# Attention's head on one Trainium2 core: input weights rounded one event later, output weights scaled on ScalarE, convolutions ahead of the last four combinations

**Trace summary.** How to read it: one execution, slowest core, us unless ns; L and a number is a source line. 1 busy time by engine, 2 the same in 40 slices (tenths; PEclk the granted TensorE clock), 3 DMA queues, 4 the chain that set the end, 5 groups by cost and what they waited for, 6 DMA issues and landing times.

```text
span 1478.0 us, 23672 instructions
## 1 busy us (share of the span) xinstructions
PE 1330.9 (90%) x7264; PEld 1156.3 (78%) x7264; DVE 903.4 (61%) x2132; ACT 691.2 (47%) x1141; POOL 961.6 (65%) x1000
## 2 busy tenths in 40 slices
PE   5798999999897489999989999896967999999993
PEld 5687888888786368888878888786756888887882
DVE  5665622364557887878878887776655522454544
ACT  2253444444444356565655565553242444444430
POOL 3577806773747587978878788730778617764746
PEclk9888999999999699999999999998988999999997
DMA  9944756786854300010000000111625657786733
GB/s 360 404 157 152 236 181 225 259 271 231 277 184 171 103 1 16 30 44 16 29 17 29 28 17 30 46 63 56 266 96 191 233 172 252 263 264 227 257 124 124
DMA packets 90242, 225.42 MB, mean 153 GB/s; under 512 B 16640, under 2 KB 28928, under 8 KB 89216
## 3 DMA queue, kind: packets, MB, share of 16 engines
q1 hardware_dynamic: 65536, 156.64, 30.1%
q0 software_dynamic: 24576, 67.14, 13.8%
HBM read 114.67 MB, written 109.05 MB: 151 GB/s over the span
## 4 chain that ended last, share of the span: by engine, by line
PE 63%; DVE 13%; issue 9%; POOL 9%; DMA 3%; ACT 2%; POOLq 0%; DVEq 0%; another core or an unknown queue 0%; ACTq 0%
PE ps L985 18%; PE ps L1014 11%; PE ps L953 6%; PE ps L1942 4%; PE ps L990 4%; PE ps L1944 4%; PE ps L1943 4%; POOL f_gbuf L454 3%; PE ps L2001 3%; POOL xg L425 3%; DVE at_xs L1741 2%; PE ps L998 2%; DMA f_gbuf<-yg,f_rows 2%; PE ps L2002 1%; PE ps L1992 1%
## 5 line engine op out<-in xcount | busy, mean ns | idle before, releaser
L425 POOL DMA_INDIRECT xg<-f_xn,f_rows x256 | 254.3, 993 | 193.4 <-DMA f_xq<-xg 81.4
L454 POOL DMA_INDIRECT f_gbuf<-yg,f_rows x256 | 271.8, 1062 | 155.6 <-DMA yg<-f_yo 79.1
L985 PE MATMUL ps<-f_wgu,f_xT 128*128 x1408 | 338.0, 384 | 0.9 <-ACT f_xT L492 0.9
L985 PEld LDWEIGHTS ps<-f_wgu,f_xT 128*128 128x128 f32 x1408 | 257.5, 193 | 29.2 <-issue 1.0
L726 DVE TENSOR_TENSOR f_h<-ps,f_sg 128x256 f32<-128x256 f32 x176 | 74.6, 424 | 243.9 <-ACT f_sg L505 243.4
L492 ACT COPY f_xT<-ps 128x512 f32<-128x512 f32 x232 | 135.7, 585 | 119.5 <-PE ps L953 108.1
L1014 PE MATMUL ps<-f_wd,f_hT 128*128 x704 | 181.3, 380 | 7.5 <-DVE f_hT L734 7.5
L505 ACT ACTIVATE f_sg<-ps 128x256 f32<-128x256 f32 x176 | 67.4, 383 | 206.4 <-PE ps L985 206.4
L1014 PEld LDWEIGHTS ps<-f_wd,f_hT 128*128 128x128 f32 x704 | 133.4, 190 | 27.6 <-issue 9.7
L752 DVE SCALAR_TENSOR_TENSOR f_xin<-f_gbuf,f_w,f_xin 128x256 f32<-128x256 f32 x256 | 128.6, 502 | 42.1 <-DMA f_gbuf<-yg,f_rows 34.7
L515 ACT COPY f_yo<-ps 128x512 f32<-128x512 f32 x176 | 103.4, 587 | 93.4 <-PE ps L1014 93.4
(11 more groups left out here) (230 smaller groups left out, 2634.7 us busy)
## 6 DMA issues: line engine op xcount, KB each, us to landing
f_xq<-xg SPq DMA_DIRECT2D x88, 512.0 KB, 4.7
yg<-f_yo SPq DMA_DIRECT2D x176, 256.0 KB, 2.6
xg<-f_gbuf SPq DMA_DIRECT2D x32, 512.0 KB, 11.3
f_wgu<-in_gate_up SPq DMA_DIRECT2D x4, 1280.0 KB, 13.9
f_xin<-in_x SPq DMA_DIRECT2D x8, 512.0 KB, 7.0
xg<-f_xn,f_rows POOLq DMA_INDIRECT x256
f_gbuf<-yg,f_rows POOLq DMA_INDIRECT x256, 3.9
x<-f_xin SPq DMA_DIRECT2D x8, 512.0 KB, 4.3
```

The costliest lines, as they stand in the source:

```text
L425: G.indirect_dma_start(xg[g], bass.IndirectOffsetOnAxis(ap=rows[g][:, b, k:k + 1], axis=0), xn[:, SUB * TILE0[g] + b, :], None, bounds_che ...
L454: G.indirect_dma_start(gbuf[:, n % GBUF, k, :], None, yg[g], bass.IndirectOffsetOnAxis(ap=rows[g][:, b, k:k + 1], axis=0), bounds_check=2 ...
L985: last = T.matmul(gu_ps[:, j % 2, s * 2 * P:(s + 1) * 2 * P], x_of(k, s, d), weight(wgu[:, :, d, :], experts[s]), start=(d == 0), stop=(d ...
```

**Old kernel.**

| what | value |
|---|---|
| time, median of three runs | 1476.64 us |
| the profiled execution's own time | 1480.07 us |
| its span | 1478.0 us |
| PE, DVE, ACT, POOL busy | 90%, 61%, 47%, 65% of the span |
| PE, DVE, ACT, POOL busy, 460 to 480 us | 17.19, 19.14, 7.33, 12.97 us of 20 |
| the same, 480 to 500 us | 6.76, 18.73, 8.08, 16.48 us of 20, PE clock 0.66 |
| the same, 500 to 520 us | 11.01, 13.70, 7.91, 3.12 us of 20, PE clock 0.74 |
| the same, 600 to 700 us | 97.55, 82.64, 60.99, 83.91 us of 100, PE clock 1.00 |
| store `x<-f_xin`, from issue to landing | 4.3 us, median of 8 |

**Reference program.**

```python
x = x + 0.5 * ffn(layernorm(x))      # first stage: 16 experts, 4 per token, and 2 shared ones
x = x + attn(layernorm(x))           # second stage
x = x + 0.5 * ffn(layernorm(x))      # third stage

def attn(x, in_proj_w, conv_w, conv_b, A_param, ln_w, ln_b, out_proj_w):
    xBC = x @ in_proj_w.T                      # xc, z (1024 each), B, C (64 each)
    xc = silu(causal_depthwise_conv(xc, conv_w) + conv_b)     # 4 taps
    y = ssd_scan(xc, B, C, A_param)            # 16 heads
    y = y * silu(z)
    yn = (y - mean(y)) / sqrt(var(y) + eps) * ln_w + ln_b
    return yn @ out_proj_w.T
```

**Change tried.** On ScalarE `round_w(0)` runs one event later, with `round_xT(0, 0)`, and `round_w(1)` one event later with `copy_bc`. The output weights are multiplied by `ln_w` by eight ScalarE instructions, which write the rounded part straight from the raw weights; the VectorE multiplication in place goes away. VectorE makes the rest with eight `scalar_tensor_tensor` instructions instead of one `tensor_tensor`, behind the last combination instead of in front of convolution 5. Convolutions 3 to 7 and the masking come ahead of the last four combinations, and `rest_of_xT(1, 1)` and `rest_of_X(0)` are put between these. The first `copy_xp` of tile 1 moves ahead of `silu_z(0)`, and the waits of GpSimd and TensorE for the output weights are moved back.

```diff
 # gpsimd
-        pool.wait_ge(s["w_lo_v"], 3)
         pool.wait_ge(s["init_a"], 7)
         pool.sem_inc(s["tap0_ready"], CT)
         first_tap(1, 1, 0)
+        pool.wait_ge(s["w_lo_v"], 3)
 # scalar
+        yield
+
         round_w(0)
-        yield
-
         round_xT(0, 0)
+        yield
+
         round_w(1)
-        yield
-
         act.wait_ge(first["stored"][4], 16)
         for i in range(2):
             copy_bc(0, 0, i)
         yield
 
         act.wait_ge(s["small_in"], 64)
+        act.wait_ge(s["w_out"], 16)
+        for n in range(YO):
+            act.wait_ge(first["yo_stored"][n], 16 * len(range(n, sum(RP), YO)))
+        for j in range(CT):
+            ins = A.activation(wout[:, j, 0, :], wout_raw[:, j, :], ACT.Identity, scale=vecs[:, 1, j:j + 1])
+        ins.then_inc(s["w_hi"], 1)
         act.wait_ge(s["w_lo_v"], 2)
...
-            if j == 3:
-                act.wait_ge(s["init_v"], 2)
-                A.copy(wout[:, :, 0, :], wout_raw).then_inc(s["w_hi"], 1)
...
         round_X(0)
+        copy_xp(1, 1, 0)
         for t in (6, 7):
             act.wait_ge(first["stored"][t], 16)
         silu_z(0)
         act.wait_ge(s["w_lo_v"], 3)
-        copy_xp(1, 1, 0)
 # vector
         convolve(0, 0, 0)
         yield
 
-        convolve(0, 0, 1)
-        yield
-
-        convolve(0, 0, 2)
-        yield
-
-        dve.wait_ge(s["bias_in_psum"], 1)
-        V.tensor_tensor(wout_raw, wout_raw, vecs[:, 1, :].unsqueeze(2).broadcast_to([P, CT, D]),
-                        ALU.mult).then_inc(s["init_v"], 1)
-        convolve(0, 0, 3)
-        yield
-
-        convolve(0, 0, 4)
-        yield
-
-        dve.wait_ge(s["w_hi"], 3)
-        V.tensor_tensor(wout[:, :, 1, :], wout_raw, wout[:, :, 0, :].bitcast(F32), ALU.subtract).then_inc(s["w_lo_v"], 1)
-        convolve(0, 0, 5)
+        for j in range(1, 3):
+            convolve(0, 0, j)
+        yield
+
+        for j in range(3, 6):
+            convolve(0, 0, j)
         rest_of_g(0, 0)
-        yield
-
         convolve(0, 0, 6)
         convolve(0, 0, 7)
         rest_of_bo(0, 0)
         mask_m(0, 0)
+        yield
+
         rest_of_xT(1, 1)
+        yield
+
+        rest_of_X(0)
+        yield
+
+        yield
+
+        dve.wait_ge(s["w_hi"], 3)
+        for j in range(CT):
+            ins = V.scalar_tensor_tensor(out=wout[:, j, 1, :], in0=wout_raw[:, j, :], scalar=vecs[:, 1, j:j + 1],
+                                         in1=wout[:, j, 0, :].bitcast(F32), op0=ALU.mult, op1=ALU.subtract)
+        ins.then_inc(s["w_lo_v"], 1)
 # tensor, project_out
+            if isinstance(c, int) and c == 0:
+                pe.wait_ge(s["w_lo_v"], 3)
...
-        pe.wait_ge(s["w_lo_v"], 3)
```

More of the change, by code:

```diff
@@ L1562, in scalar @@
         yield
+        yield
         round_w(0)
+        round_xT(0, 0)
         yield
-        round_xT(0, 0)
         round_w(1)
-        yield
         act.wait_ge(first["stored"][4], 16)
@@ L1756, in add_out, with rest_of_X @@
             V.tensor_tensor(x_res[:, q, :], xu_ps[:, 0, 0:D], x_res[:, q, :], ALU.add).then_inc(s["out_added"], 1)
+        def rest_of_X(c):
+            dve.wait_ge(s["X_hi_ready"], c + 1)
+            V.tensor_tensor(X_lo[:], xu_ps[:].rearrange("p b t -> p (b t)"), X_hi[:].bitcast(F32),
+                            ALU.subtract).then_inc(s["X_lo_ready"], 1)
         def rest_of_w(n):
```

**After the run.** New time over old: 0.9895, so faster.

The changed kernel took 1462.18 us (median of five runs, 1460.40 to 1464.79), against 1476.64 us before: 0.9895 of it, 95% interval 0.9881 to 0.9909, or 14.5 us less. The forecast was 1469 us, with 1463.5 as the lower end. The profiled execution took 1462.18 us, its span 1460.4 us. In a second group of runs the unchanged "after" took 1463.26 us against 1477.25 us, 0.9903 (0.9884 to 0.9922).

The account below looks back on a forecast made before the run. VectorE was taken to bound attention's head, TensorE what follows. VectorE's terms from 484 us put the first copy of S near 514.5 instead of 522.19; taking 7.5 us gave 1469 us, 1463.5 to 1474.5 in 8 of 10 cases.

Parts of the forecast that it names:

- That VectorE limits the head, and that what the head saves reaches the end: Attention's head: VectorE busy nearly all of 460 to 500 us; TensorE binds behind it, so savings reach the end almost whole.
- The sum over VectorE's queue: VectorE's work from the third last phase near 484 us puts the first copy of S near 514.5 instead of 522.19.
- five convolutions: VectorE in the head: convolutions 3 to 7 take 11.6 us, five times half of 4.56.
- the small rests and the mask: VectorE in the head: the small rests and the masking take some 3 us.
- four combinations: VectorE in the head: the last four combinations take 8.2 us.
- two rests: VectorE in the head: two rests take 2.5 us.
- the weights: VectorE, behind everything else: the rest of the output weights, as eight instructions of 128x256, takes about 4.1 us.
- Where that queue starts: VectorE in the head: the third last phase, where the sum begins, starts near 484 us.
- ScalarE's 7.07 us on the load of the input weights: ScalarE no longer waits there, which may shorten GpSimd's 5.51 us of waiting by 2 or 3 us.
- A part will be lost to new waits. I take 7.5 us.: Whole kernel: some of the expected gain goes to new waits, leaving 7.5 us.
- The gate and the last store: End of head: store lands about 4.3 us after the last combination, near 515; gate follows, 3 us ahead of 518.10.
- The strongest way to the other side: Head: convolutions delay combinations and last store 5 us; TensorE and ScalarE wait, kernel 1478 us; slower given 0.07.

**Why the prediction had the direction right and the size wrong.**

The main cause of the measured 14.5 us: VectorE's queue is what sets the length of attention's head, and the new order lets it run through without holes. The last combination ended as far behind the tail's first gather as before (63.2 to 63.9 us in three traces of before, 63.9 and 64.4 in two of after); from its end to the first copy of the scan's state S it took 16.2 us before, with a serial walk over TensorE, ScalarE and VectorE in between, and 4.1 us after, because the convolutions and that walk now lie ahead of it and beside it. The head, from the first gather of the tail to the second update of S, took 97.45 us before (mean of three traces) and 84.8 us after (mean of two), 12.6 us less. The new order alone, with rounding and scaling as before, cut it by 7.4 us and the kernel to 1469.84 us; the rounding one event later on top of it cut another 3.1 us, the scaling on ScalarE the last 2.1.

**That VectorE limits the head, and that what the head saves reaches the end.** Right. It was busy 57.9 of the 60 us from 460 to 520 us after the change. From the second update of S to the end the kernel took 938.4 us before and 937.6 after, and 936.3 to 939.7 in all variants: attention's steady part and the last stage gave nothing back.

**The sum over VectorE's queue.** Right in total, in part by luck. Its terms from convolution 3 to the first copy of S (five convolutions, the small rests and the mask, four combinations, two rests, the weights) add up to 29.4 us, and the trace has 476.94 to 506.20, 29.3 us. The end that the prediction named, 514.5 us from a start at 484, is 30.5 us: 1.1 us more than its terms. Two terms were off and cancel. The small rests and the mask took 1.8 us instead of 3. The four combinations took 9.8 us instead of 8.2: their first took 3.70 us instead of 2.04, beside a GpSimd instruction of 1.29 us, and the last two ran beside GpSimd's tap, its part of a convolution. The weights' rest was put at 4.1 us and measured 4.28, but for another reason: by itself it takes 3.25 us, and in both traces of the kernel after GpSimd's tap ran beside it.

**Where that queue starts: the step that failed.** The prediction started it at 484 us, 41.9 us behind the first gather, as in the trace of before. After the change convolution 3 began 38.7 us behind it. The prediction had seen ScalarE's 7.07 us on the load of the input weights, but it put this down as 2 to 3 us of GpSimd's waiting, beside the sum. ScalarE was also holding up the last shared blocks of the first stage: VectorE stood idle for ScalarE's result and TensorE for VectorE's. These are the rows of the kernel before:

```profile
449.08 0.76 DVE L730 TENSOR_TENSOR f_hT<-ps,f_sg 128x256 f32<-128x256 f32 x2 [10.59 <-ACT f_sg L508]
...
449.66 5.38 PE L990 MATMUL ps<-f_xT,f_wgu_sh 128*128 128x256 f32 x16 [4.25 <-DVE f_hT L730]
```

VectorE's whole program lay behind that. With this single step undone in the kernel after, convolution 3 began 42.3 us behind the first gather, the head grew by 3.3 us and the kernel took 1469.12 us. That this is the forecast of 1469 us is in part luck, since the forecast had counted the step and taken it off again.

Done alone, the step ended the last combination 3.2 us earlier but shortened the head by only 1.3 us. In the old order TensorE's work lies behind the last combination, and TensorE was slower there: between the last combination and the second update of S 13 of its matmuls of 128x512 took 0.6 us or more, where the others took 0.4, against 3 to 7 in the three traces of before. In the new order that work lies beside the combinations, and the step pays in full.

**"A part will be lost to new waits. I take 7.5 us."** The other half of the failed step: this had no row under it. The sum gave 7.7 us at the first copy of S without the rounding, the rounding 2 to 3 more, some 10 us in all; the discount took them off again. No wait ate them: in front of the copy of S, where VectorE had been idle 3.29 us, it now has no idle time. The head became 12.6 us shorter, of which 9.3 without the later rounding: 8.3 up to the first copy of S, and 1.0 behind it, to which the prediction gave no figure.

**The gate and the last store.** Roughly right. The gate, ScalarE's first write into the memory of the last stored tile, was forecast level with the first copy of S, and it began at 504.80 us, 1.4 us ahead of it. The store was put at 4.3 us; the gate opened 2.7 us behind the last combination. With the rest of the weights made in 2.29 us instead of 4.28 the head stayed at 84.65 us, and the gate came 1.2 to 1.7 us later. That fits the last store as the next limit, but no run moved it alone. The first copy of tile 1 had to be ahead of that gate: put back behind it, VectorE waited 4.24 us for GpSimd's tap, and the kernel took 1466.06 us.

**The strongest way to the other side**, a loss by the later store at 1478 us, did not occur. The combinations were held back by the convolutions, but the last one ended 63.9 us behind the first gather, where it had ended before (506.00 less 442.10, and 502.09 less 438.22). The first convolution began 4.2 us earlier against the first gather, and the stretch from there to the end of the last combination grew from 36.6 to 40.7 us. With the rounding at its old place the last combination did end late, 67.4 us behind the first gather, and the head was still 9.3 us shorter than before: what was lost there was less than the walk that no longer followed it.

What stays open: the medians differ by 14.5 us, the heads by 12.6. The other 1.9 us are about what execution and profile vary by outside the head (the first gather began anywhere from 437.45 to 442.20 us in fourteen traces), but all three traces of the unchanged kernel had it at 441 us or later. Sixteen idle waits in the kernel before moved it to 437.45 us and left the time at 1478.00 us. With the scaling alone the time was 0.998 of that before (0.9965 to 0.9994) with an unchanged head. Whether a small effect of the code sits in the first stage is not settled.

**What to carry to other kernels.**

Where a queue without holes sets the time, start the sum at its first instruction, and ask of each wait on another engine what that engine was holding up; an engine's in-order wait for a load belongs behind the work that others expect from it. Parts of a change may be worth little alone (1.3 and 0 us of the head here) and 5 us on top of another part, here the new order, which took away what followed them and had used up their gain. Measure a stage between two marks in the trace: single executions of the unchanged kernel lay anywhere from 1472.4 to 1483.9 us, while the distance between the marks differed by 0.3 us in three traces and could tell parts of 2 us apart.

**What the runs showed of the hardware.**

A VectorE instruction with two inputs in SBUF was held for 6.61 us where its form mostly takes 0.50, for as long as two GpSimd instructions, 1.30 and 4.53 us, ran back to back. The same pattern in the small: the last eight instructions of the combination took 4.00 us with GpSimd silent, 4.31 in the kernel after and 5.22 with all of the tap beside them, and the rest of the weights 3.25 us alone and 4.28 beside the tap's end. The Trainium skill names the cause in "SBUF — State Buffer", "Who interferes with whom": a VectorE instruction with two inputs in SBUF contends with a GpSimd instruction that reads SBUF, because its second input comes through a read interface that the two share. The trace agrees in size, and shows both GpSimd instructions inside one wait, although each is an instruction of its own. By the records VectorE's instruction began at 494.1 us, 0.5 us ahead of GpSimd's first, so who came first cannot be told from them. Work that is moved from a full VectorE to GpSimd was thus not free here: 4.28 us taken away, and a head 2.8 us longer.

TensorE's granted clock was below full where it idled: before, it had 6.76 us of work in the 20 us from 480 and was granted 0.66; after, 14.33 us of work and 0.80. Matmuls of 128x512 took 0.63 us there instead of 0.40 us. In the head of the kernel after this cost nothing that can be seen: from the first copy of S to the second update the granted clock was 0.90 in one trace and 0.79 in the other, and the stretch took 16.6 us in both. In the old order it did cost. With only the rounding one event later the granted clock was 0.54 from 532.0 to 539.5 us, close to the lower of its two levels (1.2 of 2.4 GHz), where the kernel before had 1.00 in front of the same update, and about 2 of the 3.2 us that VectorE had gained were gone by then. TensorE had stood idle some 2 us in front of this stretch in both kernels, so these rows do not say why the clock fell in one of them, and no run changed the clock alone.
